# Buffers that begin alike modulo 512 bytes, and a last down-projection tile in two column halves

## What was changed

Statistics buffers of 256 bytes now stand ahead of x, which begins at a multiple of 128 bytes; the other small ones stand behind the large ones. From x on every large buffer has a size that is a multiple of 512 bytes, so all of them have one and the same offset modulo 512. In the second ffn, the last down-projection tile is computed as two groups of 22 matmuls of 256 columns, into banks 6 and 7; each half is evicted, truncated, signed (on VectorE instead of GpSimd), added and stored by itself.

```diff
+        stats = sb("stats", [P, NT, 6])
+        mv = sb("mv", [P, NT, 2])
+        place[0] = -(-place[0] // P) * P
         x = sb("x", [P, NT, C])
...
-        stats = sb("stats", [P, NT, 6])
-        mv = sb("mv", [P, NT, 2])
-        vare = sb("vare", [P, NT, 1])
-        rstd = sb("rstd", [P, NT, 1])
-        mhalf = sb("mhalf", [P, TB, 1])
         xn_tmp = sb("xn_tmp", [P, 2, C])
...
         top = place[0]
+        vare = sb("vare", [P, NT, 1])
+        rstd = sb("rstd", [P, NT, 1])
+        mhalf = sb("mhalf", [P, TB, 1])
...
-        a_bias = sb("a_bias", [P, 3])
...
-        a_nmax = sb("a_nmax", [P, NT])
-        a_sum = sb("a_sum", [P, NT])
-        a_rec = sb("a_rec", [P, NT])
...
         ao_lo = sb("ao_lo", [P, NB, SEQ], F32R)
+        a_bias = sb("a_bias", [P, 3])
+        a_nmax = sb("a_nmax", [P, NT])
...
-            for t in range(NT):
+            for t in range(NT - 1):
                 sp.wait_ge(f_res, NT + t + 1)
                 sp.dma_start(out_t[:, t, :], x[:, t, :]).then_inc(stored, 16)
+            for half in range(2):
+                sp.wait_ge(f_res, 2 * NT + half)
+                sp.dma_start(out_t[:, NT - 1, C_HALF[half]], x[:, NT - 1, C_HALF[half]]).then_inc(stored, 16)
...
+                def last_half(half):
+                    count = f_steps * 2 + half
+                    truncate(count, 1, C_HALF[half])
+                    dve.wait_ge(f_vald, count)
+                    dve.tensor_tensor(f_val[:, 1, C_HALF[half]], f_val[:, 1, C_HALF[half]],
+                                      f_sgn[:, 1, C_HALF[half]], ALU.mult).then_inc(f_sgd, 1)
+                    add(NT - 1, count, C_HALF[half])
...
+                    whole = [(bank[4 + t % 2], slice(0, C))]
+                    halves = [(bank[6 + half], C_HALF[half]) for half in range(2)]
+                    for ps, cols in halves if n and t == NT - 1 else whole:
+                        for i in range(NI):
...
+                            pe.matmul(ps[:, cols], inner[:, i, b, q], wd_lo[:, i, cols], start=i == 0, stop=False)
...
+C_HALF = [slice(0, C // 2), slice(C // 2, C)]
```

More of the change, by code:

```diff
@@ L101, in build @@
         top = place[0]
+        vare = sb("vare", [P, NT, 1])
+        rstd = sb("rstd", [P, NT, 1])
+        mhalf = sb("mhalf", [P, TB, 1])
+        small_end = place[0]
         place[0] = after_gu
@@ L121, in build @@
         ao_lo = sb("ao_lo", [P, NB, SEQ], F32R)
+        a_bias = sb("a_bias", [P, 3])
+        a_nmax = sb("a_nmax", [P, NT])
+        a_sum = sb("a_sum", [P, NT])
+        a_rec = sb("a_rec", [P, NT])
         assert place[0] <= top
@@ L159, in build @@
         rk_sin = xn_tmp[:, 1, :].rearrange("p (t d) -> p t d", t=TB)
-        assert max(place[0], top) <= nc.sbuf_usable_end
+        assert place[0] <= top and small_end <= nc.sbuf_usable_end
         causal = tab_m[:, 0:512]
@@ L282, in _ @@
             out_t = out.rearrange("b (t p) c -> p (b t) c", p=P)
-            for t in range(NT):
+            for t in range(NT - 1):
                 sp.wait_ge(f_res, NT + t + 1)
                 sp.dma_start(out_t[:, t, :], x[:, t, :]).then_inc(stored, 16)
-            sp.wait_ge(stored, 16 * NT)
+            for half in range(2):
+                sp.wait_ge(f_res, 2 * NT + half)
+                sp.dma_start(out_t[:, NT - 1, C_HALF[half]], x[:, NT - 1, C_HALF[half]]).then_inc(stored, 16)
+            sp.wait_ge(stored, 16 * (NT + 1))
         def unit_order(table, b, first, last, group_first, group_last):
@@ L490, in ffn @@
                         run("w", 0, 0, j, None)
-                for t in range(NT):
+                for t in range(NT - n):
                     signs(f_steps * n + NB * NI + t + 1, t % 2)
@@ L622, in _, with magnitude @@
             a_weighted(1)
-            def magnitude(slot, src, scale):
-                act.activation(f_abs[:, slot, :], src, ACT.Abs, scale=scale).then_inc(f_absd, 1)
-                act.activation(f_sgn[:, slot, :], src, ACT.Sign).then_inc(f_sgnd, 1)
+            def magnitude(slot, src, scale, cols=slice(0, C)):
+                act.activation(f_abs[:, slot, cols], src, ACT.Abs, scale=scale).then_inc(f_absd, 1)
+                act.activation(f_sgn[:, slot, cols], src, ACT.Sign).then_inc(f_sgnd, 1)
             def ffn(n):
@@ L737, in _ @@
             ffn(1)
+            act.wait_ge(f_sgd, f_steps + NB * NI + NT - 2)
+            for half in range(2):
+                act.wait_ge(f_y, 2 * NT + half)
+                magnitude(1, bank[6 + half][:, C_HALF[half]], 128.0, C_HALF[half])
         @block.vector
@@ L878, in _, with truncate @@
                     ln_rest(1, t - 1)
-            def truncate(count, slot):
+            def truncate(count, slot, cols=slice(0, C)):
                 dve.wait_ge(f_absd, count)
-                dve.tensor_scalar(f_rnd[:, slot, :], f_abs[:, slot, :], 128.0, ROUND, ALU.min, ALU.add)\
+                dve.tensor_scalar(f_rnd[:, slot, cols], f_abs[:, slot, cols], 128.0, ROUND, ALU.min, ALU.add)\
                    .then_inc(f_rndd, 1)
                 dve.wait_ge(f_rndd, count)
-                dve.scalar_tensor_tensor(out=f_off[:, slot, :], in0=f_rnd[:, slot, :], scalar=ROUND,
-                                         in1=f_abs[:, slot, :], op0=ALU.subtract, op1=ALU.is_gt)\
+                dve.scalar_tensor_tensor(out=f_off[:, slot, cols], in0=f_rnd[:, slot, cols], scalar=ROUND,
+                                         in1=f_abs[:, slot, cols], op0=ALU.subtract, op1=ALU.is_gt)\
                    .then_inc(f_offd, 1)
@@ L890, in truncate @@
                 dve.wait_ge(f_sgnd, count)
-                dve.scalar_tensor_tensor(out=f_val[:, slot, :], in0=f_rnd[:, slot, :], scalar=ROUND,
-                                         in1=f_off[:, slot, :], op0=ALU.subtract, op1=ALU.subtract)\
+                dve.scalar_tensor_tensor(out=f_val[:, slot, cols], in0=f_rnd[:, slot, cols], scalar=ROUND,
+                                         in1=f_off[:, slot, cols], op0=ALU.subtract, op1=ALU.subtract)\
                    .then_inc(f_vald, 1)
@@ L933, in ffn, with add @@
                 quantized(NI - 1, 1)
[L935 to L938, removed]
+                def add(t, count=0, cols=slice(0, C)):
+                    dve.wait_ge(f_sgd, count or f_steps * n + NB * NI + t + 1)
+                    dve.scalar_tensor_tensor(out=x[:, t, cols], in0=f_val[:, t % 2, cols], scalar=127.0,
+                                             in1=x[:, t, cols], op0=ALU.min, op1=ALU.add).then_inc(f_res, 1)
+                def last_half(half):
[5 more added lines that the diff above has]
+                    add(NT - 1, count, C_HALF[half])
                 for t in range(NT + 1):
@@ L944, in ffn @@
                         ln_rest(2, t - 4)
-                    if t < NT:
+                    if t < NT - n:
                         truncate(f_steps * n + NB * NI + t + 1, t % 2)
-                    if t:
+                    if t and not (n and t == NT):
                         add(t - 1)
@@ L950, in ffn @@
                             ln_stats(2, t - 1)
+                if n:
+                    last_half(0)
+                    last_half(1)
             def run(what, g, b, arg, flags):
@@ L1219, in ffn @@
                         pe.wait_ge(f_sgnd, f_steps * n + NB * NI + t - 1)
[L1220 to L1228, removed]
+                    whole = [(bank[4 + t % 2], slice(0, C))]
+                    halves = [(bank[6 + half], C_HALF[half]) for half in range(2)]
+                    for ps, cols in halves if n and t == NT - 1 else whole:
+                        for i in range(NI):
+                            if t == 0 and i == NI - 1:
+                                pe.wait_ge(wd_done, NI * (n + 1))
+                                pe.wait_ge(f_qd, NB * NI * (n + 1) - 1)
+                            pe.matmul(ps[:, cols], inner[:, i, b, q], wd_lo[:, i, cols], start=i == 0, stop=False)
+                            r = pe.matmul(ps[:, cols], inner[:, i, b, q], wd_hi[:, i, cols], start=False,
+                                          stop=i == NI - 1)
+                        r.then_inc(f_y, 1)
                     if n == 0 and t >= 3:
```

## The computation

```python
x = x + attn_a(layernorm(x))   # one head of width 128, softmax, output projection and bias
x = x + ffn(layernorm(x))
x = x + attn_b(layernorm(x))   # 32 query heads, 8 key/value heads, width 128, rotary, causal, scaled keys
x = x + ffn(layernorm(x))      # the same weights as the first ffn

def ffn(x):                    # hidden 512, inner 1376, ternary weights
    xf = x / 128
    inter = silu(xf @ w_gate.T) * (xf @ w_up.T)
    inter_q = trunc(clip(inter * 128, -128, 127)).astype(int8)
    return trunc(clip((inter_q @ w_down.T) * 128, -128, 127)).astype(int8)
```

## Where the time went without the edit

| | us |
|---|---|
| measured, median of 3 (lowest to highest) | 1231.83 (1231.51 to 1233.43) |
| the profiled execution, its own time | 1229.36 |
| its span in the profile | 1227.6 |
| TensorE matmul, busy | 1174.3 (96%) |
| TensorE weight load, busy (overlaps matmul) | 966.9 (79%) |
| VectorE, busy | 833.5 (68%) |
| ScalarE, busy | 652.2 (53%) |
| GpSimd, busy | 453.6 (37%) |
| mean granted clock of TensorE, of full speed | 0.99 |

### Its profile

One profiled execution on the slowest core, in us unless ns is written; L12 is line 12 of the kernel. 1 busy time (PEld: TensorE's weight loads), 2 busy tenths in 40 slices (PEclk: granted clock), 3 DMA queues, 4 the chain that ended last, 5 costly groups with the idle time before them and its releaser, 6 DMA issues.

```text
span 1227.6 us, 19381 instructions
## 1 busy us (share of the span) xinstructions
PE 1174.3 (96%) x5976; PEld 966.9 (79%) x5976; DVE 833.5 (68%) x2055; ACT 652.2 (53%) x1490; POOL 453.6 (37%) x366
## 2 busy tenths in 40 slices
PE   5879999988999999999999999999999999999997
PEld 4658888876888888888888788888888876788886
DVE  6577665886676676766766666767667677676654
ACT  3634433225666665765756665666566667443421
POOL 6115444552423522622532442343342340244423
PEclk9989999998999999999999999999999999999999
DMA  5002212110100200110110110110020010022101
GB/s 210 7 11 78 77 60 61 34 35 1 47 6 10 69 9 1 51 34 0 50 36 0 43 43 0 34 51 0 26 59 1 10 52 1 27 77 66 46 9 60
DMA packets 24666, 45.76 MB, mean 37 GB/s; under 512 B 2864, under 2 KB 2864, under 8 KB 24624
## 3 DMA queue, kind: packets, MB, share of 16 engines
q1 hardware_dynamic: 22752, 41.43, 11.1%
q10 hardware_dynamic: 1872, 3.80, 0.8%
HBM read 43.12 MB, written 2.10 MB: 37 GB/s over the span
## 4 chain that ended last, share of the span: by engine, by line
PE 85%; DVE 6%; ACT 5%; POOL 2%; issue 2%; DMA 1%; POOLq 0%; ACTq 0%; DVEq 0%
PE bank L1077 17%; PE bank L1078 17%; PE bank L1079 17%; PE bank L1085 16%; PE bank L1088 9%; PE bank L1311 6%; PE bank L1226 1%; PE bank L1224 1%; ACT prob L715 1%; POOL f_val L467 1%; PE bank L1097 1%; DVE xn_tmp L778 1%; ACT qT_hi L705 1%; DVE f_off L886 1%; PE bank L1286 1%
## 5 line engine op out<-in xcount | busy, mean ns | idle before, releaser
L512 POOL TENSOR_TENSOR rq_cos<-rq_cos,rq_sin 128x512 f32<-128x512 f32 x64 | 84.1, 1314 | 286.8 <-DVE rq_sin L1005 286.3
L1039 DVE TENSOR_TENSOR pt_lo<-bank,pt_hi 128x512 fp32r<-128x512 f32 x160 | 110.2, 689 | 108.2 <-ACT pt_hi L724 106.7
L667 ACT ACTIVATE prob<-prob,rec 128x128 f32<-128x128 f32 (+3 forms) x256 | 142.2, 556 | 41.5 <-DVE rec L1055 39.7
L715 ACT ACTIVATE prob<-prob,nmax 128x128 f32<-128x128 f32 (+3 forms) x256 | 142.4, 556 | 39.3 <-DVE nmax L1031 38.7
L724 ACT ACTIVATE pt_hi<-bank 128x512 fp32r<-128x512 f32 x160 | 95.0, 594 | 113.9 <-PE bank L1311 113.8
L467 POOL TENSOR_TENSOR f_val<-f_val,f_sgn 128x512 f32<-128x512 f32 x60 | 83.0, 1384 | 180.3 <-DVE f_val L891 180.3
L1077 PE MATMUL bank<-xn_hi,wgu_lo 128*128 128x512 f32 x352 | 140.7, 400 | 3.0 <-DVE xn_lo L784 2.9
L1079 PE MATMUL bank<-xn_hi,wgu_hi 128*128 128x512 f32 x352 | 140.0, 398 | 0.0
L1078 PE MATMUL bank<-xn_lo,wgu_hi 128*128 128x512 f32 x352 | 140.0, 398 | 0.0
L518 POOL TENSOR_TENSOR qT_lo<-rq_cos,qT_hi 128x512 fp32r<-128x512 f32 x60 | 77.4, 1289 | 104.4 <-ACT qT_hi L705 104.4
L1031 DVE CUSTOM_DVE_ANT_0 prob<-bank,tab_m 128x256 f32<-128x256 f32 (+2 forms) x192 | 104.1, 542 | 0.0
(11 more groups left out here) (149 smaller groups left out, 2994.9 us busy)
## 6 DMA issues: line engine op xcount, KB each, us to landing
raw<-weights SPq DMA_DIRECT2D x150, 256.0 KB, 2.7
x<-x ACTq DMA_DIRECT2D x8, 256.0 KB, 6.2
out<-x SPq DMA_DIRECT2D x8, 256.0 KB, 2.0
tab_q<-rope_q ACTq DMA_DIRECT2D x1, 512.0 KB, 7.2
tab_k<-rope_k ACTq DMA_DIRECT2D x1, 512.0 KB, 8.0
tab_m<-masks ACTq DMA_DIRECT2D x1, 384.0 KB, 8.6
a_bo<-bo ACTq DMA_DIRECT2D x1, 256.0 KB, 6.4
a_bias<-bqkv ACTq DMA_DIRECT2D x1, 1.5 KB, 6.4
```

Source lines behind the costliest of these rows:

```text
L667: act.activation(prob[k % 2][:, h, 0:w], prob[k % 2][:, h, 0:w], ACT.Copy, scale=rec[:, k, h:h + 1]).then_inc(norm_done, 1)
L715: act.activation(prob[k % 2][:, h, 0:w], prob[k % 2][:, h, 0:w], ACT.Exp, bias=nmax[:, k, h:h + 1], scale=-1.0, accum_out=esum[:, k, h:h + ...
L1039: dve.tensor_tensor(pt_lo[:, par, :], bank[5 + par][:], pt_hi[:, par, :].bitcast(F32), ALU.subtract).then_inc(ptl_done, 1)
```

## On the chip

The edit saved 1.0% of the run time.

The kernel now takes 1218.78 us in the median of 4 executions (1217.93 to 1223.38), beside 1232.63 us for the kernel before (1231.51 to 1233.92). The ratio is 0.9895, 95% interval 0.9868 to 0.9922. The profiled execution of after has a span of 1217.3 us, beside 1227.6 us. Executions of one and the same kernel are up to 5.5 us apart here, in step with the clock that TensorE was granted: of the four of after, 1217.93 us had a mean clock of 0.995, 1218.5 and 1219.05 us one of 0.994, and 1223.38 us one of 0.988. Of the executions of the kernel before that were measured beside the experiments, those at 0.994 took 1228.3 to 1229.79 us, and one at 0.988 took 1232.76 us. So at one and the same mean clock the two kernels are some 9 to 11 us apart, and part of the 13.9 us between the medians is clock.

What follows compares the result with a forecast made beforehand. The prediction took TensorE, 96% busy, to bound the kernel. From 1231.8 us it took 11 us for the placement (10 to 14 estimated) and 1 us for the tail, giving about 1220 us, range 1212 to 1232.

Steps and rivals of the forecast that it cites:

- The sign in the profile: Before the change, matmuls with operands 352 bytes off average 398 and 397 ns, those with operands alike 391 and 390 ns.
- Gate and up, 7.4 us: Both gate/up stages: about 7 ns back on each of 1056 matmuls, 7.4 us, all of it passed on.
- wq and the key/value products in attention B, 4.6 + 2 us, less what other waits keep: Attention B: about 6 ns on 768 wq matmuls, 4.6 us, perhaps 2 us from key/value products; other waits keep some.
- The end, about 1 us: Last down-projection tile in halves: no GpSimd pass, shorter passes, VectorE adding the tile before first; gain about 1 us.
- The sum: Whole kernel: 1231.8 us less 11 for the placement and 1 for the tail, about 1220 us.
- The rival, traffic of the other engines: Matmuls: the 7 ns come from other SBUF traffic, leaving only the tail, about 1230.8 us; chance of same time 0.33.
- The slower way, more collisions at equal offsets: All 5976 matmuls: engines collide more at equal offsets, 2 ns each, 12 us, some 1243 us; chance of slower 0.09.

## Afterwards

### Why the prediction was right, and where its terms were not

The main cause of the measured gain is the offset between the two operands of the gate and up matmuls, the activations xn (streamed) and the split weights (loaded). Before the change it was 352 bytes modulo 512, after it 0. With the change the high-by-high gate and up matmuls of the second stage take 389 ns each in place of a median of 397 at the same full clock, and the two gate/up stages are 3.4 and 4.0 us shorter. With the new placement alone the kernel took 1222.62 us beside 1230.07 us. With xn alone set back to 352 bytes and all else as after the change, the kernel took 1230.09 us beside 1231.29 us for the kernel before, and the second gate/up stage 124.4 us (124.5 before, 120.5 after).

- **The sign in the profile.** The prediction took the difference between 398 and 391 ns, of matmuls whose operands lie unlike and alike, for the price of the offset. For gate and up that held: offsets of 0 and 256 bytes gave 389 ns, those of 32, 64, 96 and 352 gave medians of 393 to 397 ns. But the means over the span that it compared were no safe sign. The products of wo_lo with o_hi, which it left out, lay alike too and had a mean of 398 ns before and 397 after, with a median of 389. With that row beside the others the means would not have told alike from unlike; that it took wo_hi and wd_hi was in part luck.
- **Gate and up, 7.4 us.** The traces give 3.4 + 4.0 = 7.4 us, the first of the two between executions whose granted clock was 1.00 from 80 us on in both. TensorE sat idle for no more than 3.0 us ahead of these matmuls in the whole kernel, so each nanosecond of one is passed on.
- **wq and the key/value products in attention B, 4.6 + 2 us, less what other waits keep.** This is the term that was mis-sized. That stage became 0.8 us shorter. The prediction supposed that wq, once alike, would take the 391 ns of wo. From 305 to 985 us, at full clock, the three wq groups take 267.0 us in 675 matmuls before and 264.3 us in 672 after: from 396 to 393 ns in the mean, 2.3 ns each, some 1.7 us for all 768. What holds them at 393 ns when their operands lie alike is open. The key/value products, of 256 columns, gained nothing (189.6 us before, 190.3 after). Between the same two key/value matmuls at full clock, in 7 of the 8 groups, it is 644.3 us before and 642.9 us after, and 644.3 us again with xn alone 352 bytes off. So no wait had to keep a gain; there was little of it.
- **The end, about 1 us.** It became 1.2 us shorter, and by the steps that were named: VectorE, in order, first adds the tile before, then takes the two halves one behind the other (last add 0.9 us earlier, counted from the start of the down-projection). The store of a half lands in 1.7 us where that of a whole tile takes 2.0.
- **The sum.** Forecast were 12 us, to 1220; the medians are 13.9 us apart, at 1218.78. What the traces assign to the change is 3.4 + 4.0 + 0.8 + 1.2 = 9.4 us. A further 1.4 us between the two profiles is clock: in 250 to 260 us the granted clock was 0.83 of full speed before and 1.00 after, and that stretch was as long as before when the new placement ran alone. The rest of the difference of medians is not assigned to a stage; executions of after alone lie 5.5 us apart, the slowest at a mean clock of 0.988, the fastest at 0.995. At equal mean clock the kernels are 9.4 us apart at 0.988 (1232.76 and 1223.38 us) and 9.3 to 11.3 us at 0.994 (1228.3 to 1229.79 us; 1218.5 and 1219.05 us), which agrees with the 9.4 us. So two misses, attention B too large and the clock not foreseen, partly cancel, and that the time was met within 1.2 us is partly luck.
- **The rival, traffic of the other engines.** With the f_ buffers of the elementwise work 352 bytes off from xn, and xn alike with its weights, the kernel took 1221.55 us and each high-by-high gate and up matmul of the second stage read 389 ns. The buffer that the DMA fills with weights (raw) lay alike with xn before the change, when the matmuls were slow. No run set inner and the down-projection weights apart from the gate and up weights; against traffic in these speaks only that with xn 32 bytes off the high-by-high matmuls of the second stage all took 395 or 396 ns, though the other engines' work comes and goes in these 102 us.
- **The slower way, more collisions at equal offsets,** was not seen: matmuls of wo_hi and wd_hi, which lay alike before, kept their 391 and 390 ns.

The Trainium skill, "TensorE: Matmul & The Clock Gate", section "Step-by-step: what each phase is for", says of TensorE's two read ports that "Loading the next tile's weights doesn't steal SBUF read bandwidth from the running matmul." By that rule the offset could not matter, and the kernel would have kept its time but for the end. The runs differ: the same matmuls take 389 or 397 ns as xn is moved and all else is kept, and the measurement decides. The loads themselves do not get longer: in the second gate/up stage they have a median of 188 ns before and after, and only the matmuls lie further apart.

### What to carry to other kernels

Where matmuls run back to back with a new weight load for each, try the streamed buffer and the weight buffer at the same offset; here 0 or 256 bytes apart (modulo 512) was free, and 32, 64, 96 or 352 cost 7 ns or so in each gate and up matmul (3.5 to 3.9 us over 528 of them, about 3%), but only 2 ns in those of wq and nothing in the key/value products. Small buffers between large ones are what shifts them, so put these at the end or in groups of the right size. Judge such a change by one stage at full clock and by its own groups' medians, since a mean over the span also holds the matmuls at the lower clock and a few long ones.

### What was not expected of the hardware

- The offset works by steps that were not foreseen: 64 bytes cost nearly as much as 32 (stage 124.0 us in both), and 96 and 352 have the same durations. That fits a pattern that repeats every 256 bytes; 128, 160 and 192 were not tried for this pair.
- The key/value products did not pay for it. They are even a little slower alike; from 305 to 985 us the high-by-high group has a mean of 283 ns after the change and 280 with xn 32 bytes off. They have 256 columns, and in them xn is the loaded operand and the weights are streamed; which of the two makes the difference was not tried.
- wq, of the same shape as gate and up, paid only 2 ns in attention B, where its products stand between those of other buffers; alike it still has a mean of 393 to 394 ns there at full clock, where gate and up have 389. Why was not tried.
